# Wv loaded as eight plain f32 pieces behind three x tiles, and the first three V tiles computed slice by slice

## The edit

Wv is now loaded by the sync queue as eight plain f32 pieces of 512 KB (one for each 128 rows of the contraction), behind the x tiles 0, 1 and 2; x tile 3 stands behind the sixth piece. The pieces land in `wvf`, which lies in the part of `vK` that tiles 8 to 23 will fill, and ScalarE casts each to bf16. The first three V tiles are computed together in three PSUM tiles: slice by slice over all three for pieces 0 to 5, then tile by tile for pieces 6 and 7. GpSimd requests Wq after normalising its fifth tile and Wk after its eighth. The router's weights are prepared three tiles later (`CW_AFTER` 6), and VectorE's and ScalarE's order in the first stage is altered to match.

```diff
-CW_AFTER = 3
+CW_AFTER = 6
...
+        wvf, _ = at("wvf", [128, KD, D], F32, aV + 8 * VW * 2)
...
+        pv3 = [psA, psB, psC]
+
+        def v_bank(t):
+            return pv3[t] if t < 3 else pv[(t - 3) % 2]
...
+            def v_first():
+
+                order = [(kd, t) for kd in range(KD - 2) for t in range(3)]
+                order += [(kd, t) for t in range(3) for kd in (KD - 2, KD - 1)]
+                for kd, t in order:
+                    pe.wait_ge(e_wv, kd + 1)
+                    lhs = xT[:, kd, t * 128:(t + 1) * 128]
+                    for half in range(2):
+                        mm = pe.matmul(pv3[t][:, half * 512:(half + 1) * 512], lhs,
+                                       wv[:, kd, half * 512:(half + 1) * 512],
+                                       start=(kd == 0), stop=(kd == KD - 1))
+                    if kd == KD - 1:
+                        mm.then_inc(e_v, 1)
...
             def v_tile(t):
                 pe.wait_ge(e_xt, t + 1)
-                if t >= 2:
-                    pe.wait_ge(e_vc, t - 1)
+                pe.wait_ge(e_vc, t - 2 if t < 5 else t - 1)
                 for kd in range(KD):
-                    if t == 0 and kd % 4 == 0:
-                        pe.wait_ge(d_wv[kd // 4], 16)
...
-            turn_x(0)
-            for t in range(NT):
+            for t in range(3):
+                turn_x(t)
+            pe.wait_ge(e_xt, 3)
+            v_first()
+            turn_x(3)
+            for t in range(3, NT):
                 if t + 1 < NT:
                     turn_x(t + 1)
                 v_tile(t)
...
             for t in range(3):
                 ln1_stats(t)
-            ln1_shift(0)
-            ln1_shift(1)
-            x_turned(0)
-            router_prep()
-            for t in range(NT):
+                ln1_shift(t)
+                if t >= 1:
+                    x_turned(t - 1)
+            x_turned(2)
+            ln1_stats(3)
+            ln1_shift(3)
+            ln1_stats(4)
+            for t in range(2, NT):
+                if t + 1 < NT:
+                    x_turned(t + 1)
+                if t + 2 < NT:
+                    ln1_shift(t + 2)
                 if t + 3 < NT:
                     ln1_stats(t + 3)
...
+            def wv_cast(kd):
+                s.wait_ge(d_wv[kd], 16)
+                s.copy(wv[:, kd, :], wvf[:, kd, :]).then_inc(e_wv, 1)
...
             for t in range(3):
                 ln1_rstd(t)
-            router_norm()
+            for kd in range(KD):
+                wv_cast(kd)
+                if kd == 5:
+                    ln1_rstd(3)
             for t in range(NT):
-                if t + 3 < NT:
-                    ln1_rstd(t + 3)
                 v_out(t)
...
+                if t + 4 < NT:
+                    ln1_rstd(t + 4)
...
-            gp.dma_start(out=wv[:, 0:4, :], in_=wvr[:, 0:4, :]).then_inc(d_wv[0], 16)
-            gp.dma_start(out=wv[:, 4:8, :], in_=wvr[:, 4:8, :]).then_inc(d_wv[1], 16)
-            gp.dma_start(out=wq[:], in_=wq_h.rearrange("(oc p) d -> p oc d", p=128)
-                         ).then_inc(d_wq, 16)
-            gp.dma_start(out=wk[:], in_=wk_h.rearrange("(oc p) d -> p oc d", p=128)
-                         ).then_inc(d_wk, 16)
             for t in range(NT):
                 ln1_apply(t)
+                if t == 4:
+                    gp.dma_start(out=wq[:], in_=wq_h.rearrange("(oc p) d -> p oc d", p=128)
+                                 ).then_inc(d_wq, 16)
+                if t == 7:
+                    gp.dma_start(out=wk[:], in_=wk_h.rearrange("(oc p) d -> p oc d", p=128)
+                                 ).then_inc(d_wk, 16)
...
-            for t in range(4):
+            for t in range(3):
                 load_x(t)
+            for kd in range(KD):
+                load_wv(kd)
+                if kd == 5:
+                    load_x(3)
```

More of the change, by code:

```diff
@@ L178, in build @@
         d_x = [S("d_x%d" % i) for i in range(4)]
-        d_wv = [S("d_wv%d" % i) for i in range(2)]
+        d_wv = [S("d_wv%d" % i) for i in range(KD)]
         d_wq = S("d_wq")
@@ L196, in build @@
             S(s) for s in ("e_st", "e_rs", "e_nm", "e_xn", "e_tr", "e_xt"))
-        e_v, e_vc, e_a, e_ac, e_one = (S(s) for s in ("e_v", "e_vc", "e_a", "e_ac", "e_one"))
+        e_wv, e_v, e_vc, e_a, e_ac, e_one = (
+            S(s) for s in ("e_wv", "e_v", "e_vc", "e_a", "e_ac", "e_one"))
         e_rmm, e_rev, e_mk, e_c, e_cx = (S(s) for s in ("e_rmm", "e_rev", "e_mk", "e_c", "e_cx"))
@@ L226, in turn_x @@
                 mm.then_inc(e_tr, 1)
+            def v_first():
[10 more added lines that the diff above has]
+                        mm.then_inc(e_v, 1)
             def v_tile(t):
                 pe.wait_ge(e_xt, t + 1)
-                if t >= 2:
-                    pe.wait_ge(e_vc, t - 1)
+                pe.wait_ge(e_vc, t - 2 if t < 5 else t - 1)
                 for kd in range(KD):
-                    if t == 0 and kd % 4 == 0:
-                        pe.wait_ge(d_wv[kd // 4], 16)
                     lhs = xT[:, kd, t * 128:(t + 1) * 128]
                     for half in range(2):
-                        mm = pe.matmul(pv[t % 2][:, half * 512:(half + 1) * 512], lhs,
+                        mm = pe.matmul(v_bank(t)[:, half * 512:(half + 1) * 512], lhs,
                                        wv[:, kd, half * 512:(half + 1) * 512],
@@ L256, in qk_weight @@
                     pe.wait_ge(d_wk, 16)
+                    pe.wait_ge(e_vc, 3)
                 if a >= 2:
@@ L582, in dve_program @@
                 ln1_stats(t)
-            ln1_shift(0)
-            ln1_shift(1)
-            x_turned(0)
-            router_prep()
-            for t in range(NT):
+                ln1_shift(t)
[10 more added lines that the diff above has]
+                    ln1_shift(t + 2)
                 if t + 3 < NT:
                     ln1_stats(t + 3)
[L590 to L594, removed]
+                if t == CW_AFTER - 3:
+                    router_prep()
+                if t == CW_AFTER - 2:
                     router_scale()
@@ L659, in router_norm @@
                 s.activation(cst[:, 3:4], cst[:, 2:3], AF.Exp, scale=-0.5).then_inc(e_c2, 1)
+            def wv_cast(kd):
+                s.wait_ge(d_wv[kd], 16)
+                s.copy(wv[:, kd, :], wvf[:, kd, :]).then_inc(e_wv, 1)
             def v_out(t):
                 s.wait_ge(e_v, t + 1)
-                s.copy(vK[:, t, 0:1024], pv[t % 2][:]).then_inc(e_vc, 1)
+                s.copy(vK[:, t, 0:1024], v_bank(t)[:]).then_inc(e_vc, 1)
             def qk_weight_out(a):
@@ L710, in act_program @@
                         qk_weight_out(a)
+                if t + 4 < NT:
+                    ln1_rstd(t + 4)
+                if t == CW_AFTER - 3:
+                    router_norm()
             for m in range(KD):
@@ L770, in load_w2 @@
                         :, 4 * g:4 * g + 4, :]).then_inc(d_w2[g], 16)
-            wvr = wvT_h.rearrange("(kd p) m -> p kd m", p=128)
-            gp.dma_start(out=wv[:, 0:4, :], in_=wvr[:, 0:4, :]).then_inc(d_wv[0], 16)
-            gp.dma_start(out=wv[:, 4:8, :], in_=wvr[:, 4:8, :]).then_inc(d_wv[1], 16)
-            gp.dma_start(out=wq[:], in_=wq_h.rearrange("(oc p) d -> p oc d", p=128)
-                         ).then_inc(d_wq, 16)
-            gp.dma_start(out=wk[:], in_=wk_h.rearrange("(oc p) d -> p oc d", p=128)
-                         ).then_inc(d_wk, 16)
-            gp.dma_start(out=b2s[:], in_=b2_h).then_inc(d_b2, 16)
             for t in range(NT):
                 ln1_apply(t)
+                if t == 4:
[4 more added lines that the diff above has]
+                                 ).then_inc(d_wk, 16)
+                if t == 8:
+                    gp.dma_start(out=b2s[:], in_=b2_h).then_inc(d_b2, 16)
             gp.wait_ge(e_a, 16)
@@ L875, in store_out, with load_wv @@
                              ).then_inc(d_os[idx % 2], 16)
+            def load_wv(kd):
+                sp.dma_start(out=wvf[:, kd, :], in_=wvT_h[kd * 128:(kd + 1) * 128, :]
+                             ).then_inc(d_wv[kd], 16)
             sp.dma_start(out=ident[:], in_=ident_h).then_inc(d_id, 16)
-            for t in range(4):
+            for t in range(3):
                 load_x(t)
+            for kd in range(KD):
+                load_wv(kd)
+                if kd == 5:
+                    load_x(3)
             sp.dma_start(out=cmask[:], in_=cmask_h).then_inc(d_cst, 16)
```

## The program it belongs to

```python
# D = 1024, N = 4096 tokens a core, 8 experts of 512, top 2
h = layernorm(x)
q, k, v = h @ Wq.T, h @ Wk.T, h @ Wv.T
p = softmax(causal(q @ k.T / 32))
x = x + p @ v
z = layernorm(x)
logits = cos(z, centroids) + z @ w_route.T
gates  = softmax over the two largest logits, 0 elsewhere
x = x + sum_e gates[e] * (gelu(z @ w1[e] + b1[e]) @ w2[e] + b2[e])
```

## The kernel as it stood

| | before |
|---|---|
| time, median of 3 runs | 1702.82 us (1702.31 to 1726.84) |
| time of the profiled execution | 1700.87 us |
| its span (slowest core; the others from 1695.0) | 1699.3 us |
| PE busy | 1653.4 us, 97% |
| ACT, DVE busy | 369.0 us, 410.9 us |
| PE in the chain that ended last | 95% |
| DMA wv_s<-wvT in that chain | 2% |
| mean granted TensorE clock of the eight cores | 0.994 to 0.998 |

### Its profile

How to read it: one execution, slowest core, us unless ns; L and a number is a source line. 1 busy time by engine, 2 the same in 40 slices (tenths; PEclk the granted TensorE clock), 3 DMA queues, 4 the chain that set the end, 5 groups by cost and what they waited for, 6 DMA issues and landing times.

```text
span 1699.3 us, 23071 instructions; the slowest of 8 cores (1695.0 to 1699.3 us)
## 1 busy us (share of the span) xinstructions
PE 1653.4 (97%) x8712; PEld 816.9 (48%) x8864; DVE 410.9 (24%) x1134; ACT 369.0 (22%) x678; POOL 94.1 (6%) x90
## 2 busy tenths in 40 slices
PE   4999999999999999998999999999999999999998
PEld 2445446556465555554444444444444444444443
DVE  4634001212122325354331102112011021120210
ACT  1333330121312121223302203113022040130220
POOL 2212000000000001111000000000000000000000
PEclk8999999999999999999999999999999999999999
DMA  9732001306134246479531110210211202102101
GB/s 199 190 99 88 25 1 47 78 1 139 36 73 101 75 101 140 102 174 225 130 114 38 63 70 18 88 62 22 91 37 63 73 15 87 62 23 89 37 13 62
DMA packets 75164, 133.91 MB, mean 79 GB/s; under 512 B 37016, under 2 KB 45336, under 8 KB 73008
## 3 DMA queue, kind: packets, MB, share of 16 engines
q1 hardware_dynamic: 59344, 109.34, 20.2%
q0 software_dynamic: 15712, 23.09, 9.2%
HBM read 113.49 MB, written 42.01 MB: 92 GB/s over the span
## 4 chain that ended last, share of the span: by engine, by line
PE 95%; DMA 3%; issue 1%; DVE 0%; POOL 0%; SPq 0%; ACT 0%; DVEq 0%; POOLq 0%; ACTq 0%
PE psC L362 26%; PE psB L382 13%; PE psA L382 13%; PE psC L290 9%; PE psA L315 4%; PE psA L314 4%; PE psB L316 4%; PE psB L290 4%; PE psC L276 4%; PE psA L237 3%; PE psB L237 3%; PE psB L276 2%; PE psC L260 2%; DMA wv_s<-wvT 2%; PE ptr L338 1%; PE ptr L224 1%
## 5 line engine op out<-in xcount | busy, mean ns | idle before, releaser
L362 PE MATMUL psC<-lt,w 128*128 128x512 bf16 x2006 | 443.2, 380 | 6.2 <-DMA lt<-ln2t_scr 4.0
L362 PEld LDWEIGHTS psC<-lt,w 128*128 128x128 bf16 x2048 | 200.2, 98 | 247.9 <-issue 9.5
L697 ACT ACTIVATE hT<-psC,b1s 128x512 bf16<-128x512 f32 x256 | 175.9, 687 | 636.1 <-PE psC L362 632.9
L382 PE MATMUL psA<-w,hT 128*128 128x512 bf16 x1002 | 222.9, 379 | 1.2
L382 PE MATMUL psB<-w,hT 128*128 128x512 bf16 x1002 | 222.6, 379 | 1.4 <-issue 0.3
L571 DVE TENSOR_TENSOR hT<-hT,gbc 128x512 bf16<-128x512 bf16 x256 | 107.3, 425 | 305.5 <-ACT hT L697 305.5
L314 PE MATMUL psA<-vK,pT 128*128 128x344 bf16 x528 | 163.1, 309 | 1.8 <-DVE pT L505 1.8
L315 PE MATMUL psA<-vK,pT 128*128 128x344 bf16 x528 | 163.2, 309 | 0.0
L316 PE MATMUL psB<-vK,pT 128*128 128x337 bf16 x528 | 162.1, 307 | 0.0
L290 PE MATMUL psC<-qb,xT 128*128 128x512 bf16 (+3 forms) x748 | 159.8, 362 | 1.1
L382 PEld LDWEIGHTS psB<-w,hT 128*128 128x128 bf16 x1024 | 98.9, 98 | 122.4 <-issue 5.9
(11 more groups left out here) (83 smaller groups left out, 1020.0 us busy)
## 6 DMA issues: line engine op xcount, KB each, us to landing
xb<-x SPq DMA_DIRECT2D x64, 512.0 KB, 4.5
x_scr<-xb SPq DMA_DIRECT2D x32, 512.0 KB, 8.0
xo<-x_scr SPq DMA_DIRECT2D x32, 512.0 KB, 3.2
out<-xo SPq DMA_DIRECT2D x32, 512.0 KB, 2.6
w<-w1s POOLq DMA_DIRECT2D x8, 1024.0 KB, 25.4
ln2t_scr<-lnT SPq DMA_DIRECT2D x32, 256.0 KB, 5.8
w<-w2s POOLq DMA_DIRECT2D x8, 1024.0 KB, 15.2
lt<-ln2t_scr SPq DMA_DIRECT2D x8, 1024.0 KB, 5.7
```

The lines of the kernel that those rows point to most:

```text
L362: mm = pe.matmul(psC[:, (hk % 2) * 512:(hk % 2) * 512 + 512], w1[:, kd, hc * 128:(hc + 1) * 128], lt[:, kd, :], start=(kd == 0), stop=(kd ...
L382: pe.matmul(pv[tl % 2][:, half * 512:(half + 1) * 512], lhs, w2[:, hc, half * 512:(half + 1) * 512], start=(p == 0), stop=False)
L697: s.activation(hT[:, hc, :], psC[:, (hk % 2) * 512:(hk % 2) * 512 + 512], AF.Gelu, bias=b1s[:, hc:hc + 1]).then_inc(e_ge, 1)
```

## Expected

TensorE was taken to bound the kernel (97% of the span), so gains at the start are kept. The sum 10.5 - 1 - 2.5 - 2 = 5 us gained gave 1697.5 us, range 1693 to 1701.5.

## On the chip

The edit hardly moved the run time (-0.34%).

The changed kernel takes 1697.09 us (median of 20 runs, 1702.65 before); the ratio is 0.9966 with a 95% interval of 0.9958 to 0.9974. Within 2%, that is "same"; in microseconds it is a gain of about 5.8, clear of the scatter. The two profiled executions took 1700.87 us before and 1697.95 after, 2.9 us apart. The profiled spans are 1689.2 to 1696.4 us over the cores, 1695.0 to 1699.3 before; their means are 1693.8 and 1697.6.

A forecast was written before the change was run, and what follows sets the result against it.

The forecast's parts named there:

- a gain of 5 us in the first stage: First stage: 10.5 us earlier V tiles, less 1 for low clock, 2.5 before V tile 3, 2 waiting for x.
- Wv's second half shares the DMA engines with x and Wq: Start of the kernel before: this sharing makes Wv's second half land at 29.3 us and V tile 2 end at 41.7.
- The last Wv piece at 25 to 29 us: Start: first x tile at 6.0 us, then eleven transfers at 1.7 to 2.1 us each, bring the last Wv piece.
- the price of 1.7 us for 512 KB: DMA at the start: time per 512 KB tile, from the plain queue's 39.6% of 120 us for 14.31 MB.
- Three V tiles are done at about 31 us: First three V tiles: done at about 31 us where before it was 41.7, 10 to 11 us earlier.
- one more microsecond allowed for the low clock: First V tiles: an early low clock, 0.446 us a matmul, may take 1 us of the 10 to 11 gained.
- the last piece and ten matmuls behind it set this end: End of three V tiles: after the last piece's cast (about 1 us), ten matmuls of 0.216 us are left.
- The wait of 2 to 3 us before V tile 3: Before V tile 3: tile 4 lands only behind Wv; with statistics, scaling and transposing TensorE waits some 2 to 3 us.
- Another 2 us of waits for x while Wq and Wk load: From about 34 us: Wq and Wk compete with x; 2 to 3 us of new TensorE waits, 2 in the sum.
- The rate of one x tile in 5.1 us: While Wq and Wk load: x comes every 5.1 us under contention, while TensorE eats a tile every 3.9 us.

## Review

### Why the prediction was right, and where its steps were not

The prediction gave 1697.5 us with a range of 1693 to 1701.5; 1697.09 was measured (1702.8 less its gain of 5 would be 1697.8; the forecast is rounded down). Its sum was a gain of 5 us in the first stage, and 4.75 us were measured there between the slowest cores (4.1 in the mean of the cores). The mechanism was right: three tiles' work done while Wv lands, with less beside it. That the sum came so near was luck in part: a loss of 2 us did not occur, and a loss of 2.1 us that was not in the sum did.

The main cause of the gain: before, TensorE did half of V tile 0 and then waited 7.6 us for Wv's second half, with x tiles going beside Wv in the other queue. The timeline of core 2 before:

```profile
19.08 2.79 PE L237 MATMUL psA<-wv_s,xT 128*128 128x512 bf16 x8 [0.16 <-DMA wv_s<-wvT]
29.47 3.57 PE L237 MATMUL psA<-wv_s,xT 128*128 128x512 bf16 x8 [7.60 <-DMA wv_s<-wvT]
```

Changed, it works from 19.6 us without a wait on three tiles, and V tile 2 ends at 33.0 us (core 6) instead of 41.7 (core 2). In the mean of the cores V tile 2 ends 8.2 us earlier, and 4.3 of these are lost right behind it. Two things are needed together. With three tiles together but x still beside Wv, the second half landed at 31.8 us and the kernel took 1704.5 us, 0.1% longer than before. With Wv ahead of x but the V tiles one by one, it took 1700.2 us, a ratio of 0.9989 that is not clear of 1, and the product of Wq and Wk began 1.6 us earlier than before instead of 4.1. With both, the ratio was 0.9966. It was 0.998 (0.9967 to 0.9993) where both were had without any plain piece or cast: the old casting halves, the three tiles together, and x tile 3 onward held back until Wv had landed; there the product began 3.7 us earlier. The f32 pieces and ScalarE's casts are one way to put Wv ahead, not the cause.

Every one of these kernels but the one before also has VectorE's and ScalarE's new order and the later router weights. With the new order tile 2 is scaled at 16.1 us (core 6), before at 25.3 (core 2), so without it the three tiles could hardly have begun together at 19.6 us. It was not run alone, and what it is worth by itself is not shown.

Point by point:

- "Wv's second half shares the DMA engines with x and Wq": half wrong. With only Wq, Wk and b2 deferred, Wv landed at 28.8 instead of 29.3 us and the kernel took 1703.0 us against 1701.7 before, no faster. Wq stood behind Wv in one queue; x was the rival. The deferral is needed only because Wv moved to the other queue: with Wq and Wk requested at the start, the changed kernel took 1720.06 us and its last piece was cast at 44.6 us.
- The last Wv piece at 25 to 29 us: right, 25.4 on core 6. So was the price of 1.7 us for 512 KB.
- "Three V tiles are done at about 31 us", one more microsecond allowed for the low clock: measured 33.0 on the slowest core, 32.7 in the mean. The step that failed is that the last piece and ten matmuls behind it set this end; it gave 10.5 us less 1. TensorE set it itself: 48 matmuls from 19.6 us, some 14 of them at 0.425 us, take 13.4 us. With the last piece 5.0 us later (x tiles 3 to 6 put ahead of it) the end moved by 0.7 us only. The gain up to here was 8.6 us (41.7 less 33.0), not 9.5.
- The wait of 2 to 3 us before V tile 3: right in size, 2.6 us, wrong in cause. Tile 4 did land behind Wv, but in time: its statistics were begun at 27.4 us and done at 29.3, and the matmuls before the wait ended at 33.0. It was held by ScalarE, which evicted V tile 0 before taking the tile's root, and by VectorE, which copied tile 3 first. With root and shift moved ahead, the wait was 1.4 us and V tile 3 ran at the full clock on every core; up to its end that won 2.3 us, and 1.25 us of it were left at the product of Wq and Wk. The whole kernel's time, measured once, doesn't tell it from the change.
- Another 2 us of waits for x while Wq and Wk load: this term failed. After 37 us TensorE waits 0.2 us at most for a scaled tile, on two cores, and VectorE waits once for x, 0.2 us on one core. Beside Wq and Wk, x came in at TensorE's pace, a tile in 3.9 us. The rate of one x tile in 5.1 us was read from two arrivals in the kernel before, 10 and 11, at 58.3 and 63.4 us, and taken for the most that the queue could bring. The tile behind them was there without a wait, so that the statistics of tiles 9 to 12 began within 13.4 us, 4.5 us a tile. Why tiles 10 and 11 came late is not shown. The timeline of core 2 before:

```profile
52.60 0.70 DVE L462 BATCH_NORM_STATS2 small<-xb 128x6 f32<-128x512 f32 x1 [0.78 <-DMA xb<-x]
...
65.98 0.69 DVE L462 BATCH_NORM_STATS2 small<-xb 128x6 f32<-128x512 f32 x1
```

- Not in the sum: V tile 3 and the transposes ahead of it at the low clock, behind the wait (4.54 for 3.45 us, 1.01 for 0.45), 1.65 us; and the transposes of tile 3, 0.46 us, which now stand behind the three tiles. On cores 1 and 7 the clock stayed at 1.00 behind the same wait, and V tile 3 took 3.45 us.

The measured sum, slowest cores: 8.6 gained by the end of V tile 2; then 0.46 for tile 3's transposes, which before lay ahead of that end, 2.6 waiting and 1.65 for the clock, 4.7 in all, leave 3.9 at the end of V tile 3 (45.56 against 41.62 us). An x wait of 1.0 us that this core had before is gone too (0.2 us of idle time is new), and 4.75 us are left at the product of Wq and Wk (110.05 against 105.30). In the mean of the cores the same steps are 8.2, 4.3 lost and 0.1 won back: 4.1. The whole kernel gained about 5.8 us (4.4 to 7.2) by the ratio, where this measure gives 4.1 for two executions that lay 2.9 us apart; what the rest is, the runs don't settle.

### What to carry to other kernels

A first tile that waits for its weights can be filled with the same slices of other tiles. Count then what the new order costs behind it: here 4.3 us went right behind the three tiles. A version that still waited 3.1 to 5.1 us for the second half of the weights ended the three tiles 2.3 us earlier than before, and the kernel was no faster. In these runs a transfer was delayed by what went beside it in another queue (31.8 against 23.5 us for the same two halves) and hardly by what stood behind it in its own (0.3 us in the mean of the cores); hold the former back before changing how the transfer itself is made. And when an engine's order is rewritten for the start, look at who serves the tile after: here an eviction and a copy ahead of operations of 0.2 us each cost 2.3 us up to the next tile's end, of which 1.25 us were left at the product of Wq and Wk.

### What the runs showed of the hardware that was not expected

- Casting transfers and plain ones cost the DMA engines about the same for a byte of f32 read: in the first 120 us of the kernel before, 40.7 us (33.9%) for 12.6 MB (twice the 6.31 MB written) and 47.5 us (39.6%) for 14.31 MB, 3.2 and 3.3 us a MB. With x tile 3 onward held back until Wv was there, the casting halves landed at 23.5 us, earlier than the last plain piece of the change at 25.4, which had a fourth x tile ahead of it.
- The granted clock of the windows does not show the low level at the start. It reads 1.00 for 20 to 30 us on core 2 after, where the first matmuls start 0.425 us apart; 512 columns in 0.425 us are 1.2 GHz. Behind a wait it does show: 0.83 in the next row, and there 0.51 for 36 to 39 us, with matmuls again at that pace. The Trainium skill ("TensorE: Matmul & The Clock Gate", section "Wait — 56ns, not 53.3ns?") gives 426.7 ns from start to start at the low level and 215.7 at the full one for 512 columns; the trace agrees, 425 and 216.

```profile
20.00:30.00 10.00, 9.95 (x34) 4.00 (x35) 3.52 (x9) 3.91 (x6) 1.20 (x1) 1.00 0.99 326
30.00:40.00 10.00, 7.40 (x41) 3.79 (x40) 4.90 (x13) 3.60 (x8) 3.38 (x3) 0.83 0.29 79
```

- The same wait of 2.6 us did not always bring the low clock. Of the changed kernel's eight cores six had it behind the wait (granted clock 0.50 to 0.71 from 36 to 39 us), two did not (1.00). Nor did the low stretch at the start have one length: the three tiles took 13.0 to 13.4 us from their first matmul in the changed kernel, and 11.8 to 13.1 in the version with tile 4's scaling moved ahead, whose edit acts only behind them.
